# Six query blocks instead of five on the split value product, and four smaller moves, in a fused attention and FP4 feed-forward kernel

### What does this kernel compute?

```python
def _attn(x):                                   # x: (8, 1024, 128), 8 heads, latent width 32
    c_q, c_kv = x @ W_DQ + b_DQ, x @ W_DKV + b_DKV
    q = concat(c_q @ W_UQ + b_UQ, c_q @ W_QR + b_QR)        # per head: 128 + 32 wide
    k = concat(c_kv @ W_UK + b_UK, x @ W_KR + b_KR)
    v = c_kv @ W_UV + b_UV
    attn = softmax(q @ k.T / sqrt(160))                     # 1024 x 1024 per batch and head
    return (attn @ v).reshape(b, s, 1024) @ W_O + b_O

def _ffn(x):                                    # hidden width 352
    h = silu(fp4_linear(x, w_gate)) * fp4_linear(x, w_up)
    return fp4_linear(h, w_down)                # both operands rounded to FP4 in blocks of 16

x = x + _attn(layernorm(x))
x = x + _ffn(layernorm(x))
```

### What was edited?

NSPLIT goes from 5 to 6, so SPLIT goes from 128 to 256: the f16 low halves are 768 instead of 640 wide, `split_values` takes six blocks a tile, and `whole_values`, the copy to `ctx_t` and `turn_values` take the other two blocks, 256 columns instead of 384. The copy goes from VectorE to ScalarE, behind the exponential of half step 7. The turn of the quantized x stands behind two split tiles of step 1 instead of one. For the last two key tiles of the last head VectorE makes the low halves instead of GpSimd; GpSimd's bias addition in the tail waits for the last split contexts; and in the tail the last steady output is added behind two more steps of the quantization.

```diff
--- before.py
+++ after.py
@@ -94,7 +94,7 @@
     VALUE_LIMIT = 2.0 ** 12
     SCALE = float(DK + DR) ** -0.5
     NRING = 6
-    NSPLIT = 5
+    NSPLIT = 6
     SPLIT = NSPLIT * P - HALF
     F_TILES = {4: (0, 2), 6: (2, 5)}
     P_TILES = {5: (0, 2), 7: (2, 4)}
@@ -618,6 +618,8 @@
                         r = key_tile(n, u) % NRING
                         if u == 8 and in_stage(b, h, 1):
                             inverse_std2(n - NT)
+                        if n == B * H - 1 and u >= NSTEP - 4:
+                            continue
                         pool.wait_ge(prob_ready, NSTEP * n + u + 1)
                         if not (last and h + (u + PLEAD) // NSTEP >= H):
                             pool.wait_ge(above_ready, (NSTEP * n + u + PLEAD) // 2 + 1)
@@ -645,6 +647,7 @@
             pool.wait_ge(tiles_cleared, 2 * H)
             all_batches(batch)
             pool.wait_ge(tail_loaded, 16)
+            pool.wait_ge(values_used[0], B * H + 1)
             for g in range(2):
                 tiles = tail_x[:, 4 * g:4 * g + 4, :]
                 pool.tensor_tensor(tiles, tiles, bias_out[:, :].unsqueeze(1).to_broadcast([P, 4, D]), ALU.add).then_inc(tail_biased, 1)
@@ -730,6 +733,10 @@
                     for t, (k, m) in enumerate(IK):
                         ins = nc.scalar.copy(wdown_t[0:m, t, :], miscB[0:m, t * P:(t + 1) * P])
                     ins.then_inc(setup_act, 1)
+
+            def move_context(n):
+                act.wait_ge(whole_used, NT * (n + 1))
+                nc.scalar.copy(ctx_t[:, :], values_ps[1][:, 0:HALF - SPLIT]).then_inc(ctx_moved, 1)
 
             def exponentials(n, u):
                 tile = key_tile(n, u)
@@ -766,6 +773,8 @@
                                 cq_high(b + 1, nxt, 0, miscA)
                         if u == 7 and in_stage(b, h, 2):
                             tanh(i - 1, STEADY[3])
+                        if u == 7 and n > 0:
+                            move_context(n - 1)
                         if u in (5, 7, 9) and isinstance(b, int) and b == 0 and h == H - 1:
                             copy_ffn_weights(u // 2 - 2)
                         if u in (8, 9, 10, 11) and h in (1, 2) and not last:
@@ -847,6 +856,7 @@
             kk_high(0, 4)
             all_batches(batch)
             copy_xq_t(LAST - 1, miscB)
+            move_context(B * H - 1)
 
             def copy_context_pair(m):
                 act.wait_ge(ctx_transposed, LAST + m + 1)
@@ -1003,11 +1013,6 @@
                 nc.vector.tensor_tensor(context[par][:, 0:NSPLIT, h * DC:(h + 1) * DC], ctx_sum[:, :, :],
                                         row_sum_inv[:, 0, :].unsqueeze(2).to_broadcast([P, NSPLIT, DC]),
                                         ALU.mult).then_inc(values_used[0], 1)
-
-            def move_context(n):
-
-                dve.wait_ge(whole_used, NT * (n + 1))
-                nc.vector.tensor_copy(ctx_t[:, :], values_ps[1][:, 0:HALF - SPLIT]).then_inc(ctx_moved, 1)
 
             def normalize_whole(n, h, par):
 
@@ -1141,8 +1146,6 @@
                             cq_low(b + 1, nxt, 0, miscA)
                     if weights:
                         wquant.scales()
-                    if before:
-                        move_context(n - 1)
                     if s1:
                         residual(*tile_of(b, h, 1), STEADY[1])
                         statistics2(h, i)
@@ -1270,9 +1273,15 @@
                     kk_low(0, 3)
             kk_low(0, 4)
             all_batches(batch)
+            for t in (NT - 2, NT - 1):
+                r = key_tile(B * H - 1, 2 * t) % NRING
+                dve.wait_ge(prob_ready, NSTEP * (B * H - 1) + 2 * t + 2)
+                dve.wait_ge(split_used, NT * (B * H - 1) + t - NRING + 1)
+                nc.vector.tensor_tensor(prob_lo[:, r, 0:HALF], prob[:, r, :], prob_hi[:, r, :], ALU.subtract)
+                nc.vector.tensor_tensor(prob_lo[:, r, HALF:HALF + SPLIT], prob[:, NRING + r, 0:SPLIT],
+                                        prob_hi[:, NRING + r, 0:SPLIT], ALU.subtract).then_inc(prob_lo_ready, 1)
             normalize_split(B * H - 1, H - 1, 1)
             store_quantized(LAST - 1, quantize_both)
-            move_context(B * H - 1)
             normalize_whole(B * H - 1, H - 1, 1)
 
             def tail_gate(i):
@@ -1326,10 +1335,10 @@
                 q.largest()
                 q.scales()
                 q.invert()
+                q.divide()
+                q.exponents()
                 if g == 0:
                     add_out(B - 2, NT - 1, LAST - 1, miscB)
-                q.divide()
-                q.exponents()
                 q.steps()
                 q.add()
                 q.subtract()
@@ -1559,13 +1568,13 @@
                                     pe.wait_ge(c_ready, b + 2)
                         if d == 1:
                             if behind:
-                                split_values(*behind, F_NEXT, F_NEXT + 1, before)
+                                split_values(*behind, F_NEXT, F_NEXT + 2, before)
                             if in_stage(b, h, 4):
                                 pe.wait_ge(y_ready, i - 2)
                             if s2:
                                 turn_xq(i - 1, STEADY[2])
                             if behind:
-                                split_values(*behind, F_NEXT + 1, NT, before)
+                                split_values(*behind, F_NEXT + 2, NT, before)
                         if d == 2:
                             if s1 and h == 0:
                                 turn_context(b - 1, h, nxt, STEADY[0])
```

### What did one profiled run look like?

How to read it: one execution, slowest core, us unless ns; L and a number is a source line. 1 busy time by engine, 2 the same in 40 slices (tenths; PEclk the granted TensorE clock), 3 DMA queues, 4 the chain that set the end, 5 groups by cost and what they waited for, 6 DMA issues and landing times.

```text
span 1371.8 us, 32051 instructions
## 1 busy us (share of the span) xinstructions
PE 1288.4 (94%) x10401; PEld 848.5 (62%) x10401; DVE 1094.9 (80%) x2928; ACT 1014.6 (74%) x2146; POOL 932.9 (68%) x1682
## 2 busy tenths in 40 slices
PE   5899999999999999999999999999999999999945
PEld 3555555667666666666666666666666666666534
DVE  4366766888888888888888888888888888888677
ACT  3478777887778777887778777887878877777521
POOL 4076767767777777767777777767777777777800
PEclk8689999999999999999999999999999999999976
DMA  3210111102110111102111011101110021100000
GB/s 91 69 39 21 37 40 43 33 6 62 51 37 21 45 43 37 31 25 63 45 33 31 21 52 47 37 25 48 49 37 22 5 62 51 37 10 10 23 4 16
DMA packets 58541, 50.06 MB, mean 36 GB/s; under 512 B 15509, under 2 KB 42966, under 8 KB 58376
## 3 DMA queue, kind: packets, MB, share of 16 engines
q1 hardware_dynamic: 58376, 48.03, 12.5%
HBM read 10.04 MB, written 4.19 MB: 10 GB/s over the span
## 4 chain that ended last, share of the span: by engine, by line
PE 71%; DVE 13%; ACT 6%; issue 6%; SPq 1%; DMA 1%; POOL 0%; POOLq 0%; ACTq 0%; DVEq 0%
PE scores_ps L1442 15%; PE rowmax_ps L1425 14%; PE values_ps L1470 11%; PE values_ps L1456 4%; PE values_ps L1458 4%; DVE pair_max L983 3%; ACT above L684 3%; PE miscA L1513 3%; PE values_ps L1476 2%; PE miscA L1499 2%; PE miscB L1502 2%; PE miscB L1489 2%; ACT prob L740 2%; DVE wide_q L371 1%; PE miscB L1507 1%
## 5 line engine op out<-in xcount | busy, mean ns | idle before, releaser
L626 POOL TENSOR_TENSOR prob_lo<-prob 128x256 f16<-128x256 f32 x1024 | 615.9, 622 | 349.6 <-ACT above L684 343.7
L740 ACT ACTIVATE prob<-scores_ps 128x512 f32<-128x512 f32 x1024 | 611.5, 600 | 206.0 <-PE scores_ps L1442 204.8
L983 DVE CUSTOM_DVE_ANT_0 pair_max<-rowmax_ps,above 128x512 f32<-128x512 f32 x512 | 353.2, 690 | 193.6 <-ACT above L684 175.5
L1442 PE MATMUL scores_ps<-cq,kk 100*128 100x512 f32 x1024 | 390.4, 456 | 17.2 <-ACT prob L740 11.2
L684 ACT ACTIVATE above<-rowmax_ps 128x512 f32<-128x512 f32 x512 | 303.9, 594 | 21.7 <-PE rowmax_ps L1425 20.2
L628 POOL TENSOR_TENSOR prob_lo<-prob 128x128 f16<-128x128 f32 x512 | 254.3, 497 | 4.5 <-ACT prob L740 4.5
L1442 PEld LDWEIGHTS scores_ps<-cq,kk 100*128 100x128 f32 x1024 | 177.0, 191 | 88.5 <-issue 33.5
L1470 PE MATMUL values_ps<-prob,c_full 128*64 128x384 f32 x1024 | 222.0, 512 | 0.0
L1425 PE MATMUL rowmax_ps<-kk,cq 98*128 98x512 f32 x512 | 208.5, 407 | 10.9 <-DVE row_max L983 10.5
L1425 PE MATMUL rowmax_ps<-kk_diff,cq 98*128 98x512 f32 x512 | 206.5, 403 | 0.6 <-ACT above L684 0.5
L1456 PEld LDWEIGHTS values_ps<-cval,prob 128*128 128x128 bf16 x2560 | 174.0, 101 | 30.0 <-issue 20.3
(11 more groups left out here) (258 smaller groups left out, 1743.9 us busy)
## 6 DMA issues: line engine op xcount, KB each, us to landing
kk<-stage_hi SPq DMA_DIRECT2D x125, 66.0 KB
kk<-stage_hi SPq DMA_DIRECT2D x125, 64.0 KB
kk<-stage_lo SPq DMA_DIRECT2D x125, 64.0 KB
kk_diff<-stage_hi SPq DMA_DIRECT2D x64, 66.0 KB
x_in<-in_L_attn_h_t_dram SPq DMA_DIRECT2D x8, 512.0 KB, 4.3
out_dram<-y SPq DMA_DIRECT2D x64, 64.0 KB
x_res<-in_L_attn_h_t_dram SPq DMA_DIRECT2D x56, 64.0 KB, 1.9
cq<-cq SPq DMA_DIRECT2D x8, 392.0 KB
```

Of the source, the lines that this page charges most:

```text
L626: pool.tensor_tensor(prob_lo[:, r, part], prob[:, r, part], prob_hi[:, r, part], ALU.subtract)
L740: nc.scalar.activation(prob[:, u % 2 * NRING + tile % NRING, :], scores_ps[u % 2][:, :], ACT.Exp).then_inc(prob_ready, 1)
L983: nc.vector.tensor_tensor_reduce(out=pair_max[:, :], in0=rowmax_ps[1][:, :], in1=above[:, j % 2, :], scale=1.0, scalar=LOWEST, op0=ALU.add ...
L1442: mm(to[:, :], kk[h][:, t * P:(t + 1) * P], cq[par][h % 2][:, cols(half)], start=True, stop=True)\
```

### How long did it take before?

| | |
|---|---|
| time, median of 3 runs | 1375.57 us (1375.21 to 1376.94) |
| profiled execution | 1373.74 us, span 1371.8 us |
| TensorE busy | 1288.4 us (94%) |
| VectorE busy | 1094.9 us (80%) |
| ScalarE busy | 1014.6 us (74%) |
| GpSimd busy | 932.9 us (68%) |
| chain that ended last | TensorE 71%, VectorE 13%, ScalarE 6%, issue 6% |
| 548 to 700 us of the span: TensorE, VectorE, ScalarE, GpSimd busy | 148.80, 129.11, 121.41, 112.57 of 152 us |
| granted TensorE clock, 92 to 1300 us | 1.00 |
| granted TensorE clock, 1300 to 1372 us | 0.72 |

### What was expected?

TensorE was taken to bound the kernel from 92 to 1300 us. Its terms of -54, -13 and +31 us net -36 us, cut to -26 us for ScalarE's hold-ups, giving 1349 us with a range of 1337 to 1361 us.

### What happened to the run time?

New time over old: 0.9959, so close to no change.

The changed kernel takes 1372.14 us (median of 20 runs, 1368.13 to 1380.64), the kernel before 1377.55 us in the same comparison (20 runs, 1372.50 to 1385.41). The ratio is 0.9959, with a 95% interval of 0.9945 to 0.9974: faster by some 5 us, where 26 us were forecast. The profiled execution took 1374.54 us with a span of 1372.6 us.

The account below looks back on a forecast made before the run.

Parts of the forecast that it names:

- TensorE's own sum: TensorE's work: whole products -54 us, turn of their result -13 us, added split matmuls +31 us; net -36 us.
- the charge for GpSimd: GpSimd's third piece grows from 128 to 256 columns, 0.62 us; its 350 us of idle time hold that.
- the 10 us that it did take off TensorE's 36: ScalarE holds TensorE up in step 3 and similar steps: a quarter to a third taken off, leaving -26 us.
- The forecast's own worry about GpSimd: With ScalarE as bound in steps 3 and 4, late low halves lose 0.6 us per head: about 1380 us; slower 0.05.
- The tail was forecast to gain about 1 us: In the tail the quantization fills part of VectorE's wait for the output product ending near 1320.4 us, about 1 us.

### Why was the prediction wrong?

The forecast was 1349 us, within 1337 to 1361; the change measured 1372.14 against 1377.55 us, ratio 0.9959. The direction was right, the size about five times too large.

TensorE's own sum held: the forecast counted -36 us for it, which is -4.5 us for a batch of eight heads. A pair of whole products (probabilities in f32) went from 0.80 to 0.58 us, the turn of their result from 0.59 to 0.37 us, and the added split matmuls (probabilities as a high and a low half of 16 bits) take 30 ns each. Over heads 16 to 55 of the two profiles, with each matmul counted from its start to its end or to the start of the next, these three kinds of product take 44.95 us per batch against 50.32, which is -5.4 us.

The step that failed is the charge for GpSimd. It subtracts out the low halves of a key tile in three pieces, and the change widens the third from 128 to 256 columns. The forecast put that at nothing, because GpSimd's "350 us of idle time hold that"; the 10 us that it did take off TensorE's 36 were for ScalarE. The wider piece costs about 12 us by itself. Without that cost the ratio to the kernel before is 0.9873 (0.9834 to 0.9912), near the upper end of the forecast's range, which was 0.972 to 0.989 of the time before; with it, it is 0.9959.

**The main cause is that GpSimd's wider third piece blocks VectorE.** GpSimd had the time, but while a subtraction of low halves runs, certain operations of VectorE stand still. One of eight columns ended 20 to 24 ns behind the piece that it began in, 47 times out of 47, and its mean went from 308 to 531 ns. VectorE's row maxima come later, and TensorE's waits for them grew from 22.9 to 50.1 us. With the third piece cut back to 128 columns and all the new TensorE work kept, the kernel took 1359.23 us, ratio 0.9873 to the kernel before, about 12 us better than the change; the stretched operations were back at 321 to 650 ns and the wait at 30.1 us. The other way round, the kernel before with nothing added but 128 more columns in GpSimd's piece took 1397.85 us, ratio 1.0127, about 17 us more. The forecast's own worry about GpSimd, that low halves would arrive late at the split products, did not come: TensorE's wait for them went from 3.0 to 3.9 us.

The Trainium skill has this in "SBUF — State Buffer", section "Who interferes with whom": a port pair of the SBUF is shared between VectorE and GpSimd, and it is an exclusive lock held for a whole instruction; VectorE's operations with two SBUF inputs contend for it while GpSimd reads, and copies and scalar operations in the two-port modes too. The trace agrees: a subtraction of two SBUF tiles went from 651 to 840 ns and a scalar operation from 341 to 546 ns, while the probe reduction, one of whose inputs lies in PSUM, stayed at 687 to 689 ns. By that rule a piece that is 0.21 us longer would cost VectorE about 0.21 us each time such an operation falls into it, whatever idle time GpSimd has; that is an estimate, and the operations measured 0.19 to 0.22 us more.

The forecast also said that ScalarE would hold TensorE up in steps 3 and 4 of the eight steps of a head, and named its new copy of the contexts. TensorE does lose time to ScalarE: its waits for exponentials grew from 26.0 to 48.3 us. But the copy is not the reason: with it back on VectorE the kernel took 1370.92 us (ratio 0.9944), a batch of eight heads 156.08 against 156.06 us. A part of it is a staging copy of key rows that was there before: exponential, clipping and this copy stand in a row on ScalarE in step 2 of heads 1, 5 and 7. The second score product of step 3 waits for the exponential behind that copy. In the kernel before it began 0.11 to 0.14 us after that exponential ended, in the change 0.05 us: less than 0.1 us of the 0.22 that TensorE saves ahead of it could be had there, and the rest turns into waiting. With the staging copy half as wide that step fell by 0.21 us in each of these heads and the kernel took 1367.97 us (ratio 0.9911). In heads 3 and 4 the same product stands at 0.05 us in both kernels, so it waited before as well; that other work of ScalarE holds it there is read from the trace and was not tried.

For eight heads the ledger is: -4.5 us forecast on TensorE (36 over eight batches), -1.8 reached (157.86 to 156.06). Of the missing 2.7 us the wider GpSimd piece is 1.75 (156.06 to 154.31) and the staging copy 0.54 (156.06 to 155.52), each tried alone and not together. Some 0.4 us is not named, and 1.3 us against the -5.4 us that TensorE's products really gave; in the trace most of that stands in score products, which took 39.2 us per batch against 37.7 before and 38.6 with the narrow staging copy.

The tail was forecast to gain about 1 us. In the profiles it takes 2.4 us longer, 78.7 against 76.3 us, though its own edits pay: without them the kernel took 1378.38 us, as much as before, and the tail 82.5 us. Why the tail is longer is open. The last head was longer as well, 16.1 against 14.7 us from the last exponential of the head ahead of it to its own; with the narrow GpSimd piece it took 14.0. There the probes are over and nothing paces GpSimd: it runs its pieces end to end, and where VectorE does not stand in its way a tile starts 1.71 us behind the last against 1.50 before. That GpSimd sets the pace there is argued from these numbers, not tried alone.

A last part is TensorE's clock. In the profiled executions the eight heads behind the first take 8.2 us longer after than before (152.7 against 144.5 us). From 92 to 244 us the kernel after has 17.1 us at a granted clock of 0.50 (1.2 GHz, the lower level) and the kernel before none; there a pair of whole products takes 1.05 us instead of 0.58. By that ratio some 7.7 us of the 17.1 are lost, an estimate that accounts for most of the difference. The other six profiles follow it, whatever the kernel: 149.0 to 149.9 us with 10.2 or 13.7 us at the lower clock, 152.7 with 17.1 and 153.6 with 20.5. The profile of the kernel before was one of its executions at a high clock. Of 25 runs of that kernel in the two later comparisons the fastest, 1373.31 us, had a mean granted clock of 0.970 and the slowest, 1385.63 us, one of 0.961. Their mean is 0.966, that of the 20 runs of the change 0.962, and at the same clock of 0.965 six runs of the kernel before took 1378.9 to 1383.8 us and six of the change 1369.4 to 1371.3. So at equal clock the change is worth some 9 to 10 us, and the lower clock takes about 3 us of that away, both estimates across different comparisons. Why the clock is lower with the change is open.

### What carries over to other kernels?

Idle time of GpSimd does not make its work free: look up which VectorE operations run beside it, read their means before and after, and count what GpSimd is given as time that VectorE may lose. A saving on TensorE is worth, step by step, only as much as the engine that it waits for is done ahead of it; a step in which that engine is done just before TensorE arrives gives nothing, so the discount is made per step, not as a share of the sum. Test such a forecast from both sides: the change without the suspected load, and the old kernel with it alone.

### What was not expected of the hardware?

128 more columns in a GpSimd subtraction (0.40 to 0.61 us unblocked) stretched a VectorE operation of eight columns by 0.2 us, and on an engine with 350 us of idle time they cost 12 to 17 us of the kernel's time. The blocking goes both ways: between 244 and 1150 us, 40 of the third pieces of the changed kernel began during a multiplication of 480 columns on VectorE; they averaged 1.03 us and ended 0.47 us behind it, against 0.61 us for a third piece that met no VectorE operation.
